# Moments of two layer norms moved from VectorE to ScalarE, with one-hot marks, keeps and the last unit's end reordered

**Profile.** One profiled execution on the slowest core, in us unless ns is written; L12 is line 12 of the kernel. 1 busy time (PEld: TensorE's weight loads), 2 busy tenths in 40 slices (PEclk: granted clock), 3 DMA queues, 4 the chain that ended last, 5 costly groups with the idle time before them and its releaser, 6 DMA issues.

```text
span 1588.9 us, 19882 instructions
## 1 busy us (share of the span) xinstructions
PE 1422.8 (90%) x5560; PEld 809.2 (51%) x5560; DVE 1311.1 (83%) x1948; ACT 889.9 (56%) x1624; POOL 1174.9 (74%) x775
## 2 busy tenths in 40 slices
PE   5988988989988989898898898779999999999995
PEld 2333434444443334343343433238789989966663
DVE  7999999999999999999999989984654455556766
ACT  5647658667567375674866735437454444422444
POOL 1667667676676569898898985887777777777773
PEclk9999999999999899999999988999999999999998
DMA  6322423424324323342222322268767777743432
GB/s 203 107 86 102 138 89 119 135 72 143 120 83 152 109 87 125 119 137 98 97 98 88 111 78 65 91 242 259 211 200 199 199 196 201 199 104 79 111 108 69
DMA packets 172792, 207.80 MB, mean 131 GB/s; under 512 B 17682, under 2 KB 137234, under 8 KB 163730
## 3 DMA queue, kind: packets, MB, share of 16 engines
q1 hardware_dynamic: 154290, 169.28, 33.8%
q0 software_dynamic: 16384, 33.59, 7.5%
q10 hardware_dynamic: 2016, 3.67, 0.8%
HBM read 129.40 MB, written 77.07 MB: 130 GB/s over the span
## 4 chain that ended last, share of the span: by engine, by line
PE 43%; DVE 16%; ACT 16%; issue 14%; POOL 8%; DMA 1%; SPq 1%; DVEq 0%; ACTq 0%; POOLq 0%
ACT ARENA L1216 7%; PE Y L794 6%; DVE RB L1586 6%; PE RB L994 5%; POOL ARENA L1430 5%; PE RB L1018 5%; PE PAB L994 4%; DVE ARENA L1592 4%; PE RB L970 3%; PE PAB L725 3%; PE Y L1007 2%; PE Y L983 2%; POOL xs_scratch L384 2%; PE RB L958 2%; PE RB L960 2%
## 5 line engine op out<-in xcount | busy, mean ns | idle before, releaser
L1430 POOL TENSOR_TENSOR ARENA<-ARENA 128x2048 f32<-128x2048 f32 x127 | 575.6, 4533 | 161.3 <-DVE ARENA L1592 159.8
L1592 DVE TENSOR_TENSOR_SCAN ARENA<-ARENA,RB 128x1024 f32<-128x1024 f32 x256 | 585.4, 2287 | 9.7 <-DVE RB L1586 0.9
L794 PE MATMUL Y<-ARENA,idf 128*128 128x512 f32 x1024 | 504.6, 616 | 14.2 <-POOL ARENA L1430 13.8
L1216 ACT ACTIVATE ARENA<-dl,Aneg 128x510 f32<-128x510 f32 x512 | 337.3, 709 | 190.1 <-DVE ARENA L1592 189.2
L1586 DVE TENSOR_TENSOR RB<-xc,RB 128x1024 f32<-128x1024 f32 x256 | 309.7, 1210 | 2.8 <-PE RB L775 2.7
L1524 POOL DMA_INDIRECT rows<-ys_scratch,IDX x256 | 245.2, 958 | 86.7 <-issue 80.3
L794 PEld LDWEIGHTS Y<-ARENA,idf 128*128 128x128 f32 x1024 | 198.0, 197 | 196.2 <-issue 151.2
L775 PE MATMUL RB<-bcs,selb 96*128 96x512 bf16 x512 | 160.8, 397 | 106.8 <-DVE ARENA L1592 102.9
L384 POOL DMA_INDIRECT xs_scratch<-stage,IDX x144 | 142.5, 990 | 61.3 <-issue 35.4
L775 PEld LDWEIGHTS RB<-bcs,selb 96*128 96x128 bf16 x512 | 41.1, 100 | 282.5 <-DVE ARENA L1592 188.2
L384 POOL DMA_INDIRECT xs_scratch<-hsb,IDX x112 | 111.6, 996 | 34.2 <-issue 34.2
(11 more groups left out here) (183 smaller groups left out, 1940.2 us busy)
## 6 DMA issues: line engine op xcount, KB each, us to landing
ARENA<-c_scratch SPq DMA_DIRECT2D x64, 1024.0 KB, 5.0
xs_scratch<-zrow SPq DMA_DIRECT2D x88, 256.0 KB, 6.6
xg<-xs_scratch SPq DMA_DIRECT2D x88, 256.0 KB
ys_scratch<-yo SPq DMA_DIRECT2D x88, 256.0 KB
xn_scratch<-xn SPq DMA_DIRECT2D x16, 256.0 KB, 2.4
xn2T_scratch<-xn2T SPq DMA_DIRECT2D x16, 256.0 KB, 2.1
ARENA<-in_gate_upT SPq DMA_DIRECT2D x4, 1024.0 KB, 11.8
rows<-ys_scratch,IDX POOLq DMA_INDIRECT x256, 2.5
```

The costliest lines, as they stand in the source:

```text
L794: t = pe.matmul(Y[h][:], idf[:], state[k % H_RING][:, i * UT:(i + 1) * UT], start=False, stop=p == NPAIR - 1 and i == NP2 - 1)
L1216: t = act.activation(a[:, i, :, 1:SEQ], dl[:, u % 2, h, :, 1:SEQ], ACT.Exp, scale=Aneg[:, h, n:n + 1])
L1430: pool.tensor_tensor(state_pair[p % (H_RING // NH)], state_pair[p % (H_RING // NH)], Cq[n % CQ_RING][:, at_c:at_c + CW].unsqueeze(1).to_br ...
L1592: dve.tensor_tensor_scan(state[k % H_RING], decay[k % A_RING], RB[k % 2][:], 0.0, ALU.mult, ALU.add).then_inc(s_scan, 1)
```

**Old kernel.**

| what | value |
|---|---|
| median of 3 runs | 1595.09 us |
| the profiled execution's own time, and its span | 1590.73 us, 1588.9 us |
| busy: TensorE, VectorE, ScalarE, GpSimd | 90%, 83%, 56%, 74% |
| 200 to 480 us (four windows of 70 us): VectorE busy | 67.8 to 68.7 us of each 70 |
| the same windows: TensorE, ScalarE, GpSimd busy | 62.0 to 64.5, 44.4 to 48.7, 48.9 to 49.6 us of each 70 |
| 690 to 900 us (three windows): VectorE, GpSimd busy | 65.8 to 66.3, 63.9 to 64.2 us of each 70 |
| 1300 to 1400 us: TensorE busy | 100.0 us of 100 |
| aggregates: of raw, of X2 | 6.1 us, 6.1 us in all |

**Computes.**

```python
# x: (32, 256, 128), float32
def mamba(x):                                  # DI = 256, 16 states
    x_inner, z = split(x @ W_in.T)
    xc = silu(causal_conv4(x_inner))
    delta, B, C = split(xc @ W_x.T);  delta = softplus(delta @ W_dt.T + b_dt)
    state = exp(delta * A) * state + B * xc            # scan over 256 steps
    y = sum_s(state * C) + xc * D
    return (y * silu(z)) @ W_out.T
def moe(x):                                    # 32 experts, 4 picked, hidden 128
    weights, experts = top4(softmax(x @ router.T + bias))
    out = sum_k(weights[k] * expert[k](x))     # silu(gate) * up, then down
    return out + shared_expert(x)              # hidden 512
x2 = x + layernorm(mamba(layernorm(x)))        # the moments of the inner projected rows ("out moments")
out = x2 + layernorm(moe(layernorm(x2)))       # and those of x2 ("x2 moments") are what moves
```

**Modification.** The means and variances of the projected rows and of x2 were made on VectorE by the bn instructions. They are now made on ScalarE: for the projected rows by copies out of PSUM that give sums too, and squares of the centred rows; for x2 by copies and squares. ScalarE also keeps the picks, which GpSimd did. The one-hot marks of the second part of the units are made by one comparison on VectorE (before: GpSimd and ScalarE), and their layout is turned. One gate on VectorE stands a chunk later, and the convolution's silu waits for other semaphores. At the end of the first stage the down weights are loaded behind the gate and up weights, and the last projection is ahead of a transpose. The last unit adds its picks before its shared expert output, which comes in halves. The final norms are cut in six batches (before: five). Left out of the diff: buffers, semaphores, and turned views in the routing.

```diff
@@ -418,7 +428,7 @@
             def add_chunk(v):
-                return 4 + 77 * (v - ADDED_IN_GROUPS) // 10
+                return min(4 + 77 * (v - ADDED_IN_GROUPS) // 10, UNITS * HST - 2)
             def shared_chunk(u):
@@ -430,7 +440,7 @@
             def shared_first(u):
-                return u in EARLY or shared_chunk(u) < added_chunk(u)
+                return u in EARLY or u < UNITS - 1 and shared_chunk(u) < added_chunk(u)
             def finished_chunk(u):
@@ -438,7 +448,7 @@
             FINISHED = sorted(range(UNITS), key=finished_chunk)
-            BATCH_AT = (0, 5, 10, 14, 15, UNITS)
+            BATCH_AT = (0, 5, 9, 12, 14, 15, UNITS)
             BATCHES = len(BATCH_AT) - 1
             def batch_of(i):
@@ -593,14 +603,14 @@
                 sp.wait_ge(s_sum, UNITS * NCH - 6)
                 gate_up_quarter(2)
-                sp.wait_ge(s_cm, UNITS * NPAIR - 2)
-                weights_in(WD[:, 0:NE // 2, :], downT[:, 0:NE // 2, :], s_dw)
                 sp.wait_ge(s_scan, UNITS * NCH - 2)
                 gate_up_quarter(0)
                 sp.wait_ge(s_sum, UNITS * NCH - 4)
                 gate_up_quarter(3)
                 sp.wait_ge(s_scan, UNITS * NCH)
                 gate_up_quarter(1)
+                sp.wait_ge(s_cm, UNITS * NPAIR - 2)
+                weights_in(WD[:, 0:NE // 2, :], downT[:, 0:NE // 2, :], s_dw)
                 sp.wait_ge(s_cm, UNITS * NPAIR - 1)
                 sp.wait_ge(s_cl, 1)
...
@@ -965,11 +975,16 @@
                     pe.wait_ge(s_h, 2 * step_of_chunk(n, HST - 1) + 2)
                     if o >= 2:
                         pe.wait_ge(s_ev, o - 1)
+                    last_unit = n == UNITS - 1
                     for j in range(TPU):
+                        if last_unit and j == TPU // 2:
+                            pe.wait_ge(s_ev, o)
+                        to = PY[(o + last_unit * (2 * j // TPU)) % 2]
                         for mm in range(HST):
-                            t = pe.matmul(PY[o % 2][:, j * P:(j + 1) * P], hsb[n % 2][:, mm, j * P:(j + 1) * P], sdw[:, mm, :],
+                            t = pe.matmul(to[:, j * P:(j + 1) * P], hsb[n % 2][:, mm, j * P:(j + 1) * P], sdw[:, mm, :],
                                           start=mm == 0, stop=mm == HST - 1)
-                    t.then_inc(s_y, 1)
+                        if last_unit and j == TPU // 2 - 1 or j == TPU - 1:
+                            t.then_inc(s_y, 1)
                 def tokens_T(g):
                     if g >= ALL_GROUPS:
@@ -1027,9 +1042,9 @@
                 pe.wait_ge(s_cl, 1)
                 sum_states(last, 14)
                 sum_states(last, 15)
-                transposed2(last - 1)
                 tokens_T(0)
                 out_proj(last)
+                transposed2(last - 1)
                 pe.wait_ge(s_ew, 64)
                 for g in range(ALL_GROUPS):
                     if g in LOADED_IN_GROUPS:
...
@@ -1070,29 +1085,67 @@
             def _(act):
                 act.preload_act_table_set(EXP_LN)
-                def rstd(mv, ln, rs, ng, s_mv, s_ln, s_rs, s_ng, u):
-                    if not has(u):
-                        return
-                    act.wait_ge(s_mv, u + 1)
-                    act.activation(ln[:], mv[:, :, 1], ACT.Ln, bias=eps[:]).then_inc(s_ln, 1)
...
                 def mark(b):
-                    q = PART_OF[b] if has(b) else NPART - 1
-                    if q == NPART - 1:
-                        return
-                    first = PARTS[q][0]
+                    if not has(b) or PART_OF[b] > 0:
+                        return
                     act.wait_ge(s_away, b + 1)
                     act.activation(away, away, ACT.Abs).then_inc(s_abs, 1)
-                    if b == first and b > 0:
-                        act.wait_ge(s_idx, q)
                     act.wait_ge(s_abs, b + 1)
-                    act.activation(onehot[:, :, (b - first) * TPU:(b - first + 1) * TPU, :], away, ACT.Relu,
+                    act.activation(picked[:, :, :, b * TPU:(b + 1) * TPU], away, ACT.Relu,
                                    scale=-1.0, bias=1.0).then_inc(s_oh, 1)
+                def x2_moments(b):
+                    if not has(b):
+                        return
+                    act.wait_ge(s_res, b + 1)
+                    if b > 0:
+                        act.wait_ge(s_nnm, b)
+                        act.wait_ge(s_stx, 16 * b)
+                        act.wait_ge(s_T2, b)
+                    for j in range(TPU):
+                        t = act.activation(xn2[:, j, :], X2[:, b * TPU + j, :], ACT.Copy, accum_out=nsum[:, j:j + 1])
+                    t.then_inc(s_nsum, 1)
+                    act.wait_ge(s_nsum, b + 1)
+                    act.activation(nng[:], nsum[:], ACT.Copy, scale=-1.0 / DM).then_inc(s_nng, 1)
+                    act.wait_ge(s_nng, b + 1)
+                    for j in range(TPU):
+                        t = act.activation(xn2[:, j, :], X2[:, b * TPU + j, :], ACT.Square, bias=nng[:, j:j + 1],
+                                           accum_out=nsq[:, j:j + 1])
+                    t.then_inc(s_nsq, 1)
+                def x2_rstd(b):
+                    if not has(b):
+                        return
+                    act.wait_ge(s_nsq, b + 1)
+                    act.activation(nln[:], nsq[:], ACT.Ln, bias=eps[:], scale=1.0 / DM).then_inc(s_nln, 1)
+                    act.wait_ge(s_nln, b + 1)
+                    act.activation(nrs[:], nln[:], ACT.Exp, scale=-0.5).then_inc(s_nrs, 1)
+                def out_moments(b):
+                    if not has(b):
+                        return
+                    if b > 0:
+                        act.wait_ge(s_mnm, b)
+                        act.wait_ge(s_res, b)
+                    act.wait_ge(s_raw, b + 1)
+                    act.activation(mng[:], msum[:], ACT.Copy, scale=-1.0 / DM).then_inc(s_mng, 1)
+                    act.wait_ge(s_mng, b + 1)
+                    for j in range(TPU):
+                        t = act.activation(mo[:, j, :], raw[:, j, :], ACT.Square, bias=mng[:, j:j + 1],
+                                           accum_out=msq[:, j:j + 1])
+                    t.then_inc(s_msq, 1)
+                    act.wait_ge(s_msq, b + 1)
+                    act.activation(mln[:], msq[:], ACT.Ln, bias=eps[:], scale=1.0 / DM).then_inc(s_mln, 1)
+                    act.wait_ge(s_mln, b + 1)
+                    act.activation(mrs[:], mln[:], ACT.Exp, scale=-0.5).then_inc(s_mrs, 1)
                 def copy_xnT(f):
                     if not has(f):
...
@@ -1109,7 +1162,8 @@
                         return
                     act.wait_ge(s_px[h], f + 1)
                     if f > 1:
-                        act.wait_ge(s_yg, NH * (f - 1))
+                        act.wait_ge(s_bx, (f - 1) * NCH)
+                        act.wait_ge(s_sum, (f - 2) * NCH + NH)
                     act.activation(xc[:, f % 2, h, :], PX[h][:], ACT.Silu, bias=bcv[:, h:h + 1]).then_inc(s_xc[h], 1)
                 def silu_z(f, h):
@@ -1138,9 +1192,10 @@
                         return
                     act.wait_ge(s_po, b + 1)
                     if b > 0:
-                        act.wait_ge(s_mmv, b)
                         act.wait_ge(s_mo, b)
-                    act.activation(raw[:].rearrange("p j d -> p (j d)"), PB[:], ACT.Copy).then_inc(s_raw, 1)
+                    for j in range(TPU):
+                        t = act.activation(raw[:, j, :], PB[:, j * P:(j + 1) * P], ACT.Copy, accum_out=msum[:, j:j + 1])
+                    t.then_inc(s_raw, 1)
                 def out_norm(b):
                     if not has(b):
@@ -1241,17 +1296,19 @@
                     decays(u, 4)
                     decays(u, 5)
                     decays(u, 6)
+                    keep(u - 3)
                     decays(u, 7)
                     silu_x(u + 1, 0)
                     mark(u - 3)
                     silu_x(u + 1, 1)
+                    x2_moments(u - 2)
                     if u == -1:
                         combined_delta()
                     silu_z(u + 1, 0)
                     silu_z(u + 1, 1)
                     decays(u, 8)
                     decays(u, 9)
-                    rstd(nmv, nln, nrs, nng, s_nmv, s_nln, s_nrs, s_nng, u - 2)
+                    x2_rstd(u - 2)
                     x_norm(u + 2)
                     decays(u, 10)
...
@@ -1267,7 +1324,7 @@
                     decays(u, 15)
                     low_part(u + 1)
                     decays(u + 1, 0)
-                    rstd(mmv, mln, mrs, mng, s_mmv, s_mln, s_mrs, s_mng, u - 1)
+                    out_moments(u - 1)
                     decays(u + 1, 1)
                     copy_xn2T(u - 2)
                     copy_xnT(u + 2)
@@ -1357,7 +1414,8 @@
                     act.activation(v4[:], v4[:], ACT.Exp).then_inc(s_ex, 1)
                 last = UNITS - 1
-                rstd(nmv, nln, nrs, nng, s_nmv, s_nln, s_nrs, s_nng, last - 1)
```

(115 more changed lines are left out.)

43 lines of the change are left out of this document (13 added, 30 removed).

**Forecast.** The prediction took VectorE, busy 98% from 200 to 480 us, to bound the first stage. From 1595 us it took 28 for that stage and 9 for the tail, giving 1558 us, range 1530 to 1592.

**Outcome.** New time over old: 0.9878, so faster.

| | before | after |
|---|---|---|
| median | 1594.04 us | 1573.26 us |
| the profiled execution's span | 1588.9 us | 1570.7 us |
| end of the last scan | 1060.8 us | 1036.0 us |
| from there to the start of the last down product | 345.1 us | 355.5 us |
| from there to the end | 183.0 us | 179.2 us |

The ratio of the times is 0.9878, with a 95% interval from 0.9861 to 0.9895: faster by 1.2%. One of the executions of before took 2929.74 us and is left out of the ratio. The first stage of the kernel before ends with its last scan at 1060.8 us, some 30 us later than the about 1030 us given for it above.

The account below looks back on a forecast made before the run.

Parts of the forecast that it names:

- the about 1030 us given for it above: The prediction's length for the first stage of the kernel before: about 1030 of the 1589 us.
- faster by over 2%: Whole kernel: the outcome given the highest chance, 0.57, against 0.35 for within 2% and 0.08 for slower by over 2%.
- The step that about 4 us of marks come back on VectorE: First stage, VectorE: six comparisons for the marks cost about 4 us, estimated from four operations on 128 columns.
- The step that the first stage gives 3 us a unit for eight units and 1 to 1.5 for the seven behind, 28 us less some waits: First stage: 3 us saved in each of eight units, 1 to 1.5 in seven; 28 us after some waits for decays.
- the case that nothing else bound: First stage: if only VectorE bound it, moving the moments off VectorE would give back about 44 us.
- The reason given for the smaller gain of the late units: First stage, 690 to 900 us: GpSimd is busy 92% and loses only about 1.5 us of a unit.
- The step that ScalarE gets about 7 us more a unit and has some 12 to spare: First stage, ScalarE: twelve more operations at 0.48 us, about 7 us net a unit, against some 12 of scan waits.
- The step that between the stages the earlier weights and the longer moments cancel: Between the stages: earlier weights and the last units' longer moments on ScalarE should cancel, so no net change.
- The step that the tail gives 8 to 9 us: Tail: the last sixteen adds and an earlier batch's norms go ahead of TensorE's end, saving 8 to 9 us.
- The strongest way to the other side: First stage: costlier sums and late decays make ScalarE the bound, losing 1 to 2 us a unit; about 1605 us.

**Why the prediction was right in its range and missed in its parts.**

It said 1558 us, with 1530 to 1592; 1573.26 us was measured, a gain of 21 where 37 was forecast. What it held likeliest, faster by over 2%, did not come: it is 1.2%. In the profiled executions the gain is 24.8 us in the first stage, less 10.3 between the stages, and 3.8 behind the last down product.

**The main cause.** The first stage got faster because the moments (means and variances of two layer norms) were taken from VectorE, where VectorE was the bound: the units 3 to 7 went from 61.3 to 58.2 us each. With the moments alone put back on VectorE they took 60.9 us and the kernel 1584.04 us, 10.8 more: 23 us more in the first stage, and 12 less behind the last scan. The other half of the 21 us came from the rest of the change. Of it 3.5 us are the tail; the moved gate, the keeps, the earlier silu and the order of the weights had no run of their own. The gain is small for 40 us of work removed, for three reasons, each shown by a run: the marks, the turned layout, and the moments of the last units.

**The step that about 4 us of marks come back on VectorE: the mis-sized term.** The six comparisons that make the one-hot marks on VectorE were taken at 0.6 to 0.7 us each, from operations on 128 columns. They took 4.6 to 4.9 us each, 28 us in all, since each began 0.5 to 0.8 us behind a product of 4.53 us on GpSimd and ended 0.9 us after it. One chunk later the same instruction took 1.13 us in the first of these units and 2.3 to 3.1 us in the others, and the kernel 1564.15 us, 9.1 less. Its own work is about 1 us: 1.06 us in the second stage, where no such product ran. The price of a new operation was read from its size, not from what the neighbour does at that moment.

**The sums over the experts, in the routing, were not in the sum at all.** The turned layout of the marks makes them read every 24th word: 3.97 us instead of 1.75 for 1536 elements. It also shortened the operations by which TensorE counts the rows of each expert (from 0.82 us each to 0.33 at the first routing and 0.53 at the second), and VectorE's 4.4 us of waits for them went. With the old layout put back alone the kernel took 1565.15 us, 8.1 less, so the turned one is a loss on balance. In the second stage it gains: with all three losses undone, the counts of the third routing took 5 us more of a busy TensorE.

**The step that the first stage gives 3 us a unit for eight units and 1 to 1.5 for the seven behind, 28 us less some waits.** Measured: 24.8 us, which is near the forecast in part by luck. The early units gave the 3 us (58.2 instead of 61.3), but the units 8 to 15 gave 5 us together, as the marks and sums ate what they gained; with the marks a chunk later and the old layout back the first stage ended 41.9 us earlier than before, near the 44 us that the prediction named for the case that nothing else bound. The reason given for the smaller gain of the late units, that GpSimd bounds them, was not yet true of the kernel as changed: there VectorE, held by the marks, was busy 69.1 to 69.3 us of each 70, and GpSimd still waited 5.6 us for scans in four units. It holds for the units 10 to 13 once the marks are out of the way: with the marks a chunk later they stop at 61.6 to 62.0 us, with no wait for a scan left on GpSimd. That bound hid part of the marks' cost, which is why a term seven times too small moved the total so little. With these marks back on GpSimd and ScalarE the kernel took 1567.73 us, 5.5 less: their move was a loss too, but not one of 28 us.

**The step that ScalarE gets about 7 us more a unit and has some 12 to spare.** Right in what it says of the bound, less so in its count. Sixteen operations on 128x128 came for each unit, not twelve; each took 0.27 to 0.39 us instead of the assumed 0.48, and about 0.2 more to read its sum, partly overlapped. Its busy time rose by 81 us, 5 a unit. ScalarE's waits before the decays fell from 190 to 141 us; they were never used up.

**The step that between the stages the earlier weights and the longer moments cancel.** Wrong. The stretch from the last scan to the last down product grew from 345.1 to 355.5 us. There ScalarE has no decays but the gates of the first groups, with TensorE behind them: the moments held it 2 and 3.3 us longer than before, TensorE waited 2.71 and 4.16 us, and in 3.2 us behind each of these waits its granted clock was 0.50. With only these last moments on VectorE again the stretch was 344.8 us, the granted clock stayed at 1.00 there, and the kernel took 1564.59 us, 8.7 less. Some 5 us of that shortness are the faster counts of the turned layout: with the old layout too it was 349.8 us. So another part of the change costs almost 5 us here, and which one stays open.

**The step that the tail gives 8 to 9 us.** It gave 3.5: from TensorE's last step in the chain to the end it is 20.1 us instead of 23.6. The norms of an earlier batch, 4.63 us on ScalarE, left the chain of waits as forecast. The sixteen adds of the last picks, 5.9 us, were expected ahead of TensorE's end and stayed behind it, since in VectorE's order the mean of an earlier batch stands ahead of them and waits for ScalarE. This is read from the chain of waits; no run moved them, so that the order is the cause is not shown.

**The strongest way to the other side**, ScalarE as the bound, didn't happen: from 200 to 480 us VectorE was busy 69.3 us of each 70, so it had next to no waits for decays.

The three losses undone together (marks a chunk later, old layout, last moments on VectorE) gave 1550.03 us, 23.2 less and 0.9722 of before; alone they gave 9.1, 8.1 and 8.7.

**What to carry to other kernels.**

Before an operation is put on VectorE, look at what GpSimd runs at that very moment: the record of a blocked operation counts as busy time and hides the wait, and a shift by one step took one such operation from 4.65 to 1.13 us. Ask of every stage apart whether the engine that gets the work has room: ScalarE had it beside the scans of the first stage, and was on the critical path behind them. When a busy total doesn't fall by what was removed, compare the same shape's mean duration in the two profiles first.

**What the runs showed of the hardware that was not expected.**

- A comparison of 512 columns with both inputs in SBUF took 1.0 to 1.1 us on VectorE when no product of GpSimd ran beside it. It took 4.5 to 4.9 us when it began up to 0.9 us behind the start of such a product (4.53 us), and ended 0.9 us after it. In the old layout it was 0.7 us, 4.2 to 4.5 us, and 0.56 us after the product.
- A VectorE operation on 32 elements seems to have met the same: in the kernel after, at 525.17 us, it took 2.92 us and ended 0.06 us after GpSimd's product (from 523.52 us, 4.51 us long). In the second stage the same one took 0.18 us.

```profile
525.17 2.92 DVE L1717 TENSOR_SCALAR cnti<-incl 128x32 int32<-128x32 f32 x1
```

```profile
523.52 4.51 POOL L1489 TENSOR_TENSOR ARENA<-ARENA 128x2048 f32<-128x2048 f32 x1 [3.54 <-DVE ARENA L1626]
```

- It works the other way too: each scatter that GpSimd began during one of the six marks took 1.63 to 1.66 us instead of 1.0, and ended 0.9 us after the mark.
- A sum along a stride of 96 bytes took 2.6 ns an element on VectorE against 1.1 without; ScalarE wrote the turned marks in the same 0.63 us as the others.
- The granted clock did not fall behind every wait of TensorE: with the old layout alone it stayed at 1.00 behind a wait of 2.82 us at the second group, and was 0.50 from 1074.8 to 1077.8 us, behind one of 4.17 us at the sixth.
